# Two graph layers on one core: the first two batches multiplied in single precision, x loaded earlier and in halves

**Trace summary.** The page is one execution under the profiler, slowest core; times in us unless marked ns, Lnnn a source line. Parts: engine busy times, 40 slices in busy tenths (PEclk is TensorE's granted clock), DMA queues, the critical chain, the costliest instruction groups (busy, mean ns, idle before and its releaser), DMA issues.

```text
span 1477.9 us, 16331 instructions
## 1 busy us (share of the span) xinstructions
PE 1440.5 (97%) x6464; PEld 1190.6 (81%) x6464; DVE 1063.7 (72%) x1009; ACT 899.7 (61%) x947; POOL 44.4 (3%) x88
## 2 busy tenths in 40 slices
PE   5889999999999999999999999999999999999997
PEld 4678888888888888888888888888888888888886
DVE  5889977867766666565566758565766665699997
ACT  6788766756655555544465547454555554577886
POOL 0000000000000000000000000000000000000110
PEclk9999999999999999999999999999999999999999
DMA  9999988977877777676778879787787788899994
GB/s 376 336 351 380 378 309 288 360 282 268 322 235 269 263 262 267 230 255 223 241 286 290 322 277 335 262 320 269 281 319 280 263 298 279 292 397 387 420 421 173
DMA packets 65516, 445.81 MB, mean 302 GB/s; under 512 B 7840, under 2 KB 8096, under 8 KB 14240
## 3 DMA queue, kind: packets, MB, share of 16 engines
q1 hardware_dynamic: 59040, 423.78, 79.2%
q0 software_dynamic: 6400, 20.98, 3.7%
HBM read 434.24 MB, written 10.49 MB: 301 GB/s over the span
## 4 chain that ended last, share of the span: by engine, by line
PE 93%; ACT 2%; DVE 2%; DMA 2%; issue 1%; SPq 0%; POOLq 0%; POOL 0%; ACTq 0%; DVEq 0%
PE acc L774 61%; PE acc L783 30%; DMA x_raw<-in_x_dram 2%; DVE low L391 1%; ACT high L550 1%; PE nat L818 1%; ACT x_raw L537 1%; PE side L810 0%; PE nat L792 0%; DVE x_sum L378 0%; PE nat L804 0%; ACT normed L618 0%; PE side L804 0%; DVE bn L416 0%; ACT x_split L542 0%
## 5 line engine op out<-in xcount | busy, mean ns | idle before, releaser
L391 DVE TENSOR_TENSOR low<-adj_in,high 128x2048 fp32r<-128x2048 f32 x400 | 910.1, 2288 | 316.9 <-ACT high L550 314.6
L550 ACT CAST high<-adj_in 128x2048 fp32r<-128x2048 f32 x400 | 761.0, 1920 | 368.7 <-PE acc L774 282.9
L774 PE MATMUL acc<-high,x_split 128*128 128x512 f32 x2304 | 635.3, 395 | 28.3 <-ACT high L550 28.3
L774 PEld LDWEIGHTS acc<-high,x_split 128*128 128x128 f32 x2304 | 432.9, 190 | 119.7 <-ACT high L550 19.6
L774 PE MATMUL acc<-high,y_split 128*128 128x512 f32 x1792 | 499.7, 390 | 0.0
L774 PEld LDWEIGHTS acc<-high,y_split 128*128 128x128 f32 x1792 | 334.9, 188 | 69.1
L783 PE MATMUL acc<-low,x_split 128*128 128x512 f32 x1152 | 363.3, 390 | 0.0
L783 PE MATMUL acc<-low,y_split 128*128 128x512 f32 x896 | 294.4, 389 | 0.0
L783 PEld LDWEIGHTS acc<-low,x_split 128*128 128x128 f32 x1152 | 216.9, 188 | 45.8
L783 PEld LDWEIGHTS acc<-low,y_split 128*128 128x128 f32 x896 | 168.2, 188 | 35.2
L557 ACT ACTIVATE acc_sb<-acc,by_row 128x512 f32<-128x512 f32 x16 | 11.0, 688 | 56.2 <-PE acc L783 56.2
(11 more groups left out here) (58 smaller groups left out, 298.7 us busy)
## 6 DMA issues: line engine op xcount, KB each, us to landing
adj_in<-in_adj_dram SPq DMA_DIRECT2D x400, 1024.0 KB, 5.6
part_scratch<-normed POOLq DMA_DIRECT2D x19, 256.0 KB, 5.2
x_raw<-in_x_dram SPq DMA_DIRECT2D x8, 512.0 KB, 7.5
h_in<-in_L_gnn_h_dram POOLq DMA_DIRECT2D x16, 256.0 KB, 5.0
part_in<-part_scratch POOLq DMA_DIRECT2D x16, 256.0 KB, 6.3
out_dram<-normed POOLq DMA_DIRECT2D x16, 256.0 KB, 8.0
normed<-part_scratch POOLq DMA_DIRECT2D x8, 256.0 KB, 5.3
part_scratch<-h_in POOLq DMA_DIRECT2D x5, 256.0 KB, 7.1
```

What stands on the lines that cost most here:

```text
L391: nc.vector.tensor_tensor(low[:, t, :, :], adj_in[:, t, :, :], high[n % HIGHS][:, :, :].bitcast(F32), ALU.subtract).then_inc(low_ready, 1)
L550: nc.scalar.copy(high[n % HIGHS][:, :, :], adj_in[:, t, :, :]).then_inc(high_ready, 1)
L774: last = nc.tensor.matmul(to, split[:, k * BATCH + s, u, :], high[n % HIGHS][:, s, :], start=begins_here and s == 0 and u == 1, stop=False)
```

**Old kernel.**

| what | value |
|---|---|
| time, median of 3 | 1481.2 us (1480.6 to 1481.26) |
| the profiled execution: time, span | 1479.66 us, 1477.9 us |
| PE, VectorE (DVE), ScalarE (ACT) busy | 97%, 72%, 61% |
| DMA | 445.81 MB, mean 302 GB/s |
| chain that ended last | PE 93%, ACT 2%, DVE 2%, DMA 2% |
| 120 to 140 us | PE busy 20.00 of 20.00 us, DMA share 1.00 at 384 GB/s |
| 160 to 200 us | PE busy 40.00 of 40.00 us, DMA share 0.99 at 373 GB/s |
| 200 to 240 us | PE busy 40.00 of 40.00 us, DMA share 0.82 at 291 GB/s |
| first matmul | 11.67 us |
| one single-precision matmul of 128 columns (L818) | 275 ns |

**Computes.**

```python
# x: 8192 x 128, adj: 8192 x 8192, float32
def L0(x, adj, h):
    return 0.9 * (adj @ x) + 0.1 * h
def L1(values, adjacency, W, b):
    fc = values @ W + b
    d = jnp.sum(adjacency, axis=1)
    dinv = 1.0 / (jnp.sqrt(d) + 1e-8)
    return (adjacency * dinv[:, None] * dinv[None, :]) @ fc
x = layernorm(x + L0(x, adj, h))
x = layernorm(x + L1(x, adj, W, b))
```

**Modification.** Batches 0 and 1 are multiplied directly, float32 x by float32 adjacency, 4 matmuls each, with no cast, no subtraction and no split of x ahead of them. For these two, x chunk 0 and batch 0 are loaded in two halves each and x is summed and centred by halves. On the queue, chunks 1 and 2 of x are asked for between the first batches, and later ones three chunks ahead. With four batches to a round, VectorE sums the next chunk of x between the round's first and second subtraction, as before; ScalarE centres and splits it, with VectorE, after the round's third batch (before: after the second).

```diff
+WHOLE = 2
 def new_x(n):
     c = n // (2 * PER_CHUNK) + 1
-    return c if n % (2 * PER_CHUNK) == 1 and c < CHUNKS else None
+    return c if n % (2 * PER_CHUNK) == 0 and c < CHUNKS else None
...
 # SyncE
-            load_x(0)
-            for n in range(4):
+            half = BATCH // 2
+            v, c, k, _ = batches[0]
+            sp.dma_start(x_raw[:, 0, 0:BATCH, :], x[0][:, 0:BATCH, :]).then_inc(x_first_loaded, 16)
+            sp.dma_start(adj_in[:, 0, 0:half, :], adj[place(v), c][:, 0:half, :]).then_inc(adj_first_loaded, 16)
+            sp.dma_start(x_raw[:, 0, BATCH:, :], x[0][:, BATCH:, :]).then_inc(x_loaded[0], 16)
+            sp.dma_start(adj_in[:, 0, half:, :], adj[place(v), c][:, half:BATCH, :]).then_inc(adj_loaded[0], 16)
+            load_adj(1)
+            load_x(1)
+            for n in range(2, 6):
                 load_adj(n)
-            load_x(1)
-            for n in range(4, RING):
+            load_x(2)
+            for n in range(6, RING):
                 load_adj(n)
...
             for n in range(TOTAL):
-                if new_x(n) and new_x(n) + 1 < CHUNKS:
-                    load_x(new_x(n) + 1)
                 if n + RING < TOTAL:
                     sp.wait_ge(multiplied, n + 1)
                     load_adj(n + RING)
+                if n % (2 * PER_CHUNK) == 0 and n // (2 * PER_CHUNK) + 3 < CHUNKS:
+                    load_x(n // (2 * PER_CHUNK) + 3)
...
 # VectorE
+            def sum_first_x():
+                for k, loaded in enumerate((x_first_loaded, x_loaded[0])):
+                    of = slice(k * BATCH, (k + 1) * BATCH)
+                    dve.wait_ge(loaded, 16)
+                    nc.vector.tensor_reduce(x_sum[:, 0, of], x_raw[:, 0, of, :], AX_X, ALU.add).then_inc(x_summed, 1)
+                    dve.wait_ge(x_summed, k + 1)
+                    nc.vector.memset(x_raw[:, 0, of, F - 1], 1.0).then_inc(x_ones, 1)
...
-            sum_x(0)
+            sum_first_x()
             low_of_x(0)
             for n in range(TOTAL):
+                if n >= WHOLE:
+                    lower(n)
                 if new_x(n):
                     sum_x(new_x(n))
-                lower(n)
-                if new_x(n):
-                    low_of_x(new_x(n))
+                if n > 1 and new_x(n - 2):
+                    low_of_x(new_x(n - 2))
...
 # ScalarE
             def prepare(c):
+                if c == 0:
+                    centre(0, 0, BATCH, 1)
+                    centre(0, BATCH, SLICES, 2)
+                else:
+                    centre(c, 0, SLICES, c + 2)
...
             for n in range(TOTAL):
-                heighten(n)
-                if new_x(n):
-                    prepare(new_x(n))
+                if n >= WHOLE:
+                    heighten(n)
+                if n > 1 and new_x(n - 2):
+                    prepare(new_x(n - 2))
...
 # TensorE
+            def whole(n):
+                v, c, k, _ = batches[n]
+                pe.wait_ge(x_ones, n + 1)
+                pe.wait_ge(x_shifted, n + 1)
+                bank_free(n)
+                for s in range(BATCH):
+                    if n == 0 and s == 0:
+                        pe.wait_ge(adj_first_loaded, 16)
+                    if s == (BATCH // 2 if n == 0 else 0):
+                        pe.wait_ge(adj_loaded[n], 16)
+                    last = nc.tensor.matmul(acc[bank(v)][:, :], x_raw[:, c, k * BATCH + s, :], adj_in[:, n, s, :],
+                                            start=n == first_batch[v] and s == 0, stop=False)
+                last.then_inc(multiplied, 1)
...
             for n in range(TOTAL):
-                highs(n)
-                if n > 0:
+                if n < WHOLE:
+                    whole(n)
+                else:
+                    highs(n)
+                if n > WHOLE:
                     lows(n - 1)
```

More of the change, by code:

```diff
@@ L287, in bass_adj_resnorm @@
         adj_loaded = [sem(f"adj_loaded{s}") for s in range(RING)]
+        adj_first_loaded = sem("adj_first_loaded")
+        x_first_loaded = sem("x_first_loaded")
         x_loaded = [sem(f"x_loaded{c}") for c in range(CHUNKS)]
@@ L378, in sum_x @@
                 nc.vector.tensor_reduce(x_sum[:, c % 2, :], x_raw[:, c, :, :], AX_X, ALU.add).then_inc(x_summed, 1)
-                dve.wait_ge(x_summed, c + 1)
+                dve.wait_ge(x_summed, c + 2)
                 nc.vector.memset(x_raw[:, c, :, F - 1], 1.0).then_inc(x_ones, 1)
+            def sum_first_x():
[5 more added lines that the diff above has]
+                    nc.vector.memset(x_raw[:, 0, of, F - 1], 1.0).then_inc(x_ones, 1)
             def low_of_x(c):
@@ L389, in lower @@
                 t = n % RING
-                dve.wait_ge(high_ready, n + 1)
+                dve.wait_ge(high_ready, n + 1 - WHOLE)
                 nc.vector.tensor_tensor(low[:, t, :, :], adj_in[:, t, :, :],
@@ L530, in _, with centre @@
         def _(act):
-            def prepare(c):
-                act.wait_ge(x_summed, c + 1)
-                nc.scalar.activation(x_shift[:, c % 2, :], x_sum[:, c % 2, :], ACT.Copy,
+            def centre(c, first, end, done):
+                act.wait_ge(x_summed, done)
+                nc.scalar.activation(x_shift[:, c % 2, first:end], x_sum[:, c % 2, first:end], ACT.Copy,
                                      scale=-1.0 / F).then_inc(x_shift_ready, 1)
-                act.wait_ge(x_shift_ready, c + 1)
-                for s in range(SLICES):
+                act.wait_ge(x_shift_ready, done)
+                for s in range(first, end):
                     last = nc.scalar.activation(x_raw[:, c, s, 0:F - 1], x_raw[:, c, s, 0:F - 1], ACT.Identity,
@@ L539, in prepare @@
                 last.then_inc(x_shifted, 1)
-                act.wait_ge(x_shifted, c + 1)
-                act.wait_ge(x_ones, c + 1)
+            def prepare(c):
+                if c == 0:
[3 more added lines that the diff above has]
+                    centre(c, 0, SLICES, c + 2)
+                act.wait_ge(x_shifted, c + 2)
+                act.wait_ge(x_ones, c + 2)
                 nc.scalar.copy(x_of(c)[:, :, 0, :], x_raw[:, c, :, :]).then_inc(x_high, 1)
@@ L546, in heighten @@
                 act.wait_ge(adj_loaded[t], 16 * (n // RING + 1))
-                if n >= HIGHS:
-                    act.wait_ge(highs_used, n - HIGHS + 1)
-                    act.wait_ge(low_ready, n - HIGHS + 1)
+                if n >= HIGHS + WHOLE:
+                    act.wait_ge(highs_used, n - HIGHS + 1 - WHOLE)
+                    act.wait_ge(low_ready, n - HIGHS + 1 - WHOLE)
                 nc.scalar.copy(high[n % HIGHS][:, :, :], adj_in[:, t, :, :]).then_inc(high_ready, 1)
@@ L760, in bank_free @@
                     pe.wait_ge(part_summed, rank[v] - 1)
+            def whole(n):
[11 more added lines that the diff above has]
+                last.then_inc(multiplied, 1)
             def highs(n):
                 v, c, k, known = batches[n]
-                if visits[v] == (FIRST, 0, 0) and k == 0:
+                if visits[v] == (FIRST, 0, 0) and k == 0 or n == WHOLE:
                     pe.wait_ge(x_low, c + 1)
@@ L769, in highs @@
                 bank_free(n)
-                pe.wait_ge(high_ready, n + 1)
+                pe.wait_ge(high_ready, n + 1 - WHOLE)
                 for s in range(BATCH):
@@ L779, in lows @@
                 t, k = n % RING, batches[n][2]
-                pe.wait_ge(low_ready, n + 1)
+                pe.wait_ge(low_ready, n + 1 - WHOLE)
                 for s in range(BATCH):
```

**Forecast.** The prediction took PE's matmuls as the bound over nearly the whole span, with DMA setting the pace until about 190 us; 6.4 us of unused DMA plus about half a microsecond for the start gave 1481.2 - 6.9 = 1474.3 us, range 1470.3 to 1478.3.

**Effect.** Faster: a run takes 1.2% less time than it did.

| | before | changed |
|---|---|---|
| time, median | 1480.9 us (1479.94 to 1481.26) | 1462.44 us (1461.86 to 1462.78) |
| ratio | | 0.988, 95% interval 0.9867 to 0.9892 |
| span of the profiled execution | 1477.9 us | 1460.8 us |
| PE busy | 1440.5 us | 1439.3 us |
| PE's waits in the first 200 us | 28.3 us | 12.3 us |

The kernel is 18.5 us faster, more than twice what was forecast. The spans differ by 17.1 us, and the last two lines of the table account for it: 16.0 us fewer waits and 1.2 us less matmul time.

A forecast was written before the change was run, and what follows sets the result against it.

The forecast's parts named there:

- The direction, and where the time lies: First 120 us: faster by over 0.2% (chance 0.89), only from PE's 28.3 us of waits for ScalarE casts; later PE is full.
- DMA sets the pace: Until about 190 us: DMA, full at 384 GB/s, limits the gain to its unused 6.4 us from 20 to 120 us.
- The cause named: First 120 us: x requested late holds up ScalarE's casts; one chunk took 13.95 us to land.
- The start: Before the first matmul: it comes at about 6 us instead of 11.67, adding about half a microsecond of gain.
- The forecast's half microsecond of gain: At the kernel's start: the gain added for the earlier first matmul, about half a microsecond.
- The bound on the dearer products: First two batches on PE: four single-precision products take at most 4.4 us, against 2.73 us for 12 products.
- the extra cost: First two batches on PE: single precision adds up to 3.4 us, hidden under the DMA's pace.
- The way to slower: Early batches: x asked three chunks ahead takes the queue from adjacency, 3.4 us paid in full, 1484.6 us; slower 0.04.

**Why the prediction was wrong.**

The main cause, in one sentence: ScalarE and VectorE no longer wait for each other in every round of four batches, which alone, put into the kernel before, brought 1479.01 us to 1467.33 us (11.7 us); the earlier requests for x bring 5 to 6 us more (with both, and nothing else of the change, the kernel took 1461.96 us beside 1480.87 before), and single precision brings nothing.

- **The direction, and where the time lies, were right.** The forecast was a gain from PE's waits for ScalarE in the first 120 us. PE's waits fell from 28.3 us, all for ScalarE, to 12.3 us, 6.3 of them for ScalarE and 6.0 for the first load, and from 120 to 240 us PE is full in both kernels, so the gain stays.
- **The step that failed is the size of the gain: "DMA sets the pace", at 384 GB/s, so that only 6.4 us could be had.** The forecast read a DMA busy share of 1.00 at 384 GB/s as full DMA. It was DMA at the pace at which PE asked: PE takes 1,048,576 bytes in 2.73 us, which is 384 GB/s, and each new batch is requested when one is multiplied. With requests waiting (batches in the chain took 12.47 and 12.27 us to land), the same DMA moved 411 to 424 GB/s from 20 to 120 us of the changed kernel, at a share of 1.00 to 1.02. By bytes the sum comes out: in 0 to 120 us the five windows from 20 us on gained (420+418+419+424+411) - (383+343+336+333+363) = 334 GB/s over 20 us, 6.7 MB, and the first lost 372 - 344 = 28, 0.6 MB; 6.1 MB are 5.8 batches, at 2.73 us 15.9 us of matmuls, against 16.0 us by which PE's waits fell. The kernel before had shown a rate above 384 in its first 20 us: the 5 us windows from 5 us on read 413, 423 and 436 GB/s. The Trainium skill, page "Perfetto Trace Analysis", section "Identifying the Most-Contended Engine", says that DMA is to be judged by its throughput and not by its occupancy, which 16 engines make misleading; this trace agrees, with shares of 0.99 to 1.02 at anything from 377 to 424 GB/s in windows of 20 us. The Trainium skill, on the same page, section "Engine Utilization", puts the ceiling of one core's 16 engines at about 435 GB/s; the 424 sustained here fit below it.
- **The cause named was the smaller one.** The forecast put the waits down to x requested late, from one landing of 13.95 us in the chain. That is a real part: with the requests alone put back, the changed kernel took 1467.91 us instead of 1462.44. But the chain of the kernel before held, between 39.01 and 52.47 us, a turn of 13.46 us with no DMA in it: VectorE subtracts three batches, sums x, ScalarE centres and splits it and only then casts the next batch for VectorE. ScalarE idled 23.5 us behind VectorE's sum and VectorE 14.2 us behind ScalarE's split, over the eight chunks of x (some of the first behind late landings). With that order alone put back, x still requested early, the changed kernel took 1473.91 us. The move of one batch in the program order was in the diff, and the forecast gave it no term. Without these waits a round fell from 13.5 to 11.5 us on average, close to the 11.4 us that VectorE itself needs (13.46 less the 2.07 us that it waited in that turn).
- **The clock had no term either.** In the kernel before, the granted clock of TensorE was 0.50, its lower level of 1.2 GHz, from 23.39 to 27.20 us, after PE had idled 5.62 us; the first eight matmuls there took 3.78 us, and two more groups of eight, behind gaps of 2.27 and 2.63 us, took 3.55 and 3.57 us; behind a gap of 2.24 us without such a drop eight took 2.12 us. With the order and the requests changed and all batches in parts, the clock is 1.00 from 20 to 120 us, and PE's busy time is 1436.2 us instead of 1440.5. So of that kernel's 17.2 us of shorter span 12.9 are less idle time and 4.3 less busy time.
- **The start was sized right in its first step and is worth nothing in the end.** The first matmul was put at about 6 us and came at 5.97 instead of 11.67. With all batches in parts and the rest of the change kept, the first matmul came at 13.80 us and the kernel took 1462.05 us: against it, single precision saves 3.1 us of PE's idle time and costs 3.5 us of busy time. The 7.8 us of lead shrink to 0.8 us by the fourth batch, because the two batches take longer in single precision, and PE then waits 2.0 and 3.3 us for ScalarE, the first time since batch 2 has only just landed, the second because ScalarE prepares the next chunk of x first. The forecast's half microsecond of gain is too small for these runs to tell from nothing.
- **The bound on the dearer products held in steady running and not at the start.** Four products were put at 4.4 us or less against 2.73 in parts. With PE running steadily, the single-precision weight loads, two to a product, start 0.43 us apart (13.02, 13.45, 13.88 us), so four products take 3.4 us. But the first two batches together took 9.79 us, over the 8.8 us of the bound: at first the loads started 0.86 us apart (6.95, 7.81 us), and the second half of batch 0 made them wait 1.36 us. The forecast had the extra cost, up to 3.4 us for two batches, hide under the DMA's pace; it stands in PE's busy time, as the 3.5 us above, and is made up for by the shorter idle time.
- **The way to slower did not show.** It said that x asked for earlier would take the queue from the adjacency. In the changed kernel ScalarE does wait 7.2 us in all for batches to land, but at 411 to 424 GB/s DMA brings x and the adjacency, and PE's gaps after 25 us are 0.60 and 0.37 us.

**What to carry to other kernels.**

When two engines work through their steps in program order and feed each other, look for a round in the chain of waits that has no DMA in it and is longer than either engine's own work; moving one engine's step a batch later can remove most of both waits. A busy share of 1.00 of the DMA engines does not say that no more can be moved (here it stood at 1.00 at 383 and at 411 GB/s): the rate counts, and it is read where several requests wait. A wait of PE can cost more than its own length, where the granted clock is low after it. An earlier first matmul is worth only what remains of it when the supply behind it sets the pace again.

**What the runs showed that was not expected.**

- DMA sustained 411 to 424 GB/s from 20 to 120 us on one core, while PE was busy for 95.8, VectorE for 95.7 and ScalarE for 91.9 of these 100 us; at the pace of PE's requests the same share showed 377 to 384.
- Three kernels with first matmuls at 5.97, 12.05 and 13.80 us ended within half a microsecond of each other (spans 1460.8, 1460.7 and 1460.4 us).
- The parts add up to within about a microsecond. Where the kernel before took 1479.01 us, the order alone brought 11.7 us, and the whole change but with all batches in parts 17.0 us, which leaves 5.3 for the requests. Against the changed kernel's 1462.44 us, putting only the requests back costs 5.5 us and putting only the order back 11.5.
